# Both exponential factors of a recurrence step from one GpSimd difference, with two relus on ScalarE and no arguments formed on TensorE

**Profiler page.** One profiled execution on the slowest core, in us unless ns is written; L12 is line 12 of the kernel. 1 busy time (PEld: TensorE's weight loads), 2 busy tenths in 40 slices (PEclk: granted clock), 3 DMA queues, 4 the chain that ended last, 5 costly groups with the idle time before them and its releaser, 6 DMA issues.

```text
span 484.2 us, 6803 instructions
## 1 busy us (share of the span) xinstructions
PE 412.4 (85%) x2387; PEld 311.1 (64%) x2395; DVE 384.5 (79%) x806; ACT 256.2 (53%) x387; POOL 276.4 (57%) x280
## 2 busy tenths in 40 slices
PE   5899986768788887888848989999999999999844
PEld 5654443556677666666733958787878787877733
DVE  4779986999999999999738658788878878786562
ACT  1248775543533444434144357575757575758453
POOL 2133530999898889888530354656555565643332
PEclk9999999888988898889966999999999999999896
DMA  8700000000000000000040000101010101000011
GB/s 325 245 4 1 1 2 0 0 1 1 0 0 2 0 1 0 0 1 0 1 165 7 0 1 0 35 1 32 1 35 1 33 1 34 1 29 6 1 34 41
DMA packets 10489, 12.66 MB, mean 26 GB/s; under 512 B 600, under 2 KB 9176, under 8 KB 10456
## 3 DMA queue, kind: packets, MB, share of 16 engines
q1 hardware_dynamic: 9592, 9.77, 6.2%
q10 hardware_dynamic: 864, 2.47, 1.3%
HBM read 8.99 MB, written 3.24 MB: 25 GB/s over the span
## 4 chain that ended last, share of the span: by engine, by line
PE 70%; DVE 15%; ACT 6%; issue 6%; POOL 1%; DMA 1%; ACTq 0%; POOLq 0%; DVEq 0%
PE psum L1191 16%; PE psum L1337 14%; PE psum L1262 10%; PE psum L1253 5%; PE psum L1254 5%; PE psum L1381 3%; PE psum L1341 3%; PE psum L1185 2%; PE psum L1370 2%; PE psum L1291 2%; PE psum L1292 2%; PE psum L1369 2%; DVE arena L738 1%; ACT z L1061 1%; ACT z L1059 1%
## 5 line engine op out<-in xcount | busy, mean ns | idle before, releaser
L1337 PE MATMUL psum<-vf_w,arena 128*128 128x192 f32 x396 | 72.4, 334 | 2.1 <-ACT arena L1096 1.9
L1337 PEld LDWEIGHTS psum<-vf_w,arena 128*128 128x128 f32 x396 | 65.7, 194 | 3.9 <-ACT arena L1096 2.4
L1262 PE MATMUL psum<-arena,id 128*128 128x272 f32 (+1 forms) x240 | 59.2, 394 | 7.0 <-POOL arena L446 5.0
L1253 PE MATMUL psum<-k_all,id 128*128 128x272 f32 (+1 forms) x96 | 37.5, 480 | 27.5 <-DVE arena L738 23.7
L1262 PEld LDWEIGHTS psum<-arena,id 128*128 128x128 f32 x240 | 46.4, 194 | 16.1 <-DVE arena L732 7.7
L1091 ACT ACTIVATE arena<-psum,bias 128x512 f32<-128x512 f32 (+1 forms) x54 | 34.9, 651 | 32.6 <-PE psum L1191 32.6
L1253 PEld LDWEIGHTS psum<-k_all,id 128*128 128x128 f32 x96 | 21.9, 238 | 36.0 <-issue 31.6
L1107 ACT ACTIVATE arena<-psum,col,scale 128x512 f32<-128x512 f32 (+1 forms) x54 | 35.2, 746 | 6.7 <-PE psum L1370 6.7
L483 POOL TENSOR_SCALAR rs<-mv 128x4 f32<-128x4 f32 (+1 forms) x9 | 2.4, 267 | 62.0 <-DVE mv L815 62.0
L433 POOL TENSOR_TENSOR arena<-arena 128x1056 f32<-128x1056 f32 x12 | 23.4, 1947 | 24.0 <-DVE psum L696 24.0
L1254 PE MATMUL psum<-arena,z 128*128 128x272 f32 (+1 forms) x96 | 36.3, 467 | 0.0
(11 more groups left out here) (179 smaller groups left out, 1106.2 us busy)
## 6 DMA issues: line engine op xcount, KB each, us to landing
hid<-txt SPq DMA_DIRECT2D x8, 384.0 KB, 3.7
out<-hid SPq DMA_DIRECT2D x8, 384.0 KB
arena<-kf_src ACTq DMA_DIRECT2D x1, 768.0 KB, 6.9
arena<-w SPq DMA_DIRECT2D x1, 768.0 KB, 5.9
arena<-rows SPq DMA_DIRECT2D x1, 672.0 KB, 4.4
arena<-attn_w ACTq DMA_DIRECT2D x1, 576.0 KB, 4.7
vf_w<-vf_src ACTq DMA_DIRECT2D x1, 576.0 KB, 9.4
arena<-tok_w SPq DMA_DIRECT2D x1, 576.0 KB, 11.2
```

Source lines behind the costliest of these rows:

```text
L1253: pe.matmul(gain[par][:, cols], id32[:], slot(k_all, j)[:, at:at + n], start=True, stop=False)
L1262: mm = pe.matmul(gain[par][:, cols], id32[:], part, start=i == 0, stop=i == 2)
L1337: pe.matmul(ps[:, 0:C], kf[:, g, cols], vf_w[:, g], start=g == 0, stop=g == G - 1)
```

**Timings so far.**

- median of 3: 485.94 us
- profiled execution, time and span: 486.36 us, 484.2 us
- PE busy: 412.4 us (85%)
- DVE busy: 384.5 us (79%)
- ACT busy: 256.2 us (53%)
- POOL busy: 276.4 us (57%)
- mean granted TensorE clock: 0.937 of full

**Computes.**

```python
def _wkv_scan(w, k, v):                      # w = decay / T
    def step(carry, kv):
        a, b, m = carry
        kt, vt = kv
        mm = jnp.maximum(m + w, kt)
        e1 = jnp.exp(m + w - mm)             # "decay" factor
        e2 = jnp.exp(kt - mm)                # "gain" factor
        return ((e1 * a + e2 * vt, e1 * b + e2, mm), (a, b, m))
    ...
# once forward, once backward in time, then
kk = kt + u
M = jnp.maximum(jnp.maximum(mf, mb), kk)
ef, eb, ec = jnp.exp(mf - M), jnp.exp(mb - M), jnp.exp(kk - M)
y = (ef * af + eb * ab + ec * vt) / (ef * bf + eb * bb + ec)
```

**Change tried.** GpSimd's first difference of a slot becomes k minus the exclusive envelope, d = k - m, instead of m - env. With w the decay rate, env = max(m + w, k), so the gain factor is exp(-relu(w - d)) and the decay factor exp(-relu(d - w)). ScalarE takes two relus and two exponentials per slot, where it took two exponentials. The first relu overwrites the envelope, so it waits for GpSimd's second difference as well (`mix_arg`). The 16 matmuls per slot that formed k - env are gone, with the negated identity. ScalarE's order in a round changes: the reciprocal of the previous slot first, the mix exponentials last. VectorE has the same instructions in the rounds.

```diff
             def arguments(j, par):
                 pool.wait_ge(peak_step, j + 1)
                 at_least(pool, sums_a_ready, j - 1)
-                nc.gpsimd.tensor_tensor(halves(decay[par]), excl(env[par]), incl(env[par]), ALU.subtract).then_inc(decay_arg, 1)
+                nc.gpsimd.tensor_tensor(halves(decay[par]), twice(slot(k_all, j)), excl(env[par]), ALU.subtract).then_inc(lead_ready, 1)
...
+            for at, n, tail_ in ((0, B, ""), (B, PAIRS, "_b")):
+                did(V.tensor_scalar(rate[:, 2, at:at + n], vec("decay" + tail_).to_broadcast([P, n]), -1.0 / T, None, ALU.mult))
...
-            V.tensor_scalar(minus_id, id32[:], -1.0, None, ALU.mult).then_inc(edges_ready, 1)
...
             def maxima(j, par):
...
                 at_least(dve, mix_arg, j - 1)
-                at_least(dve, gain_arg, j - 1)
+                at_least(dve, gain_exp, j - 1)
...
             def decays(j, par):
-                act.wait_ge(decay_arg, j + 1)
-                A.activation(decay[par], decay[par], ACT.Exp, bias=rate[:, 0, bass.ds(j, 1)]).then_inc(decay_exp, 1)
+
+                act.wait_ge(lead_ready, j + 1)
+                act.wait_ge(mix_arg, j + 1)
+                A.activation(incl(env[par]), halves(decay[par]), ACT.Relu, bias=rate[:, 0, bass.ds(j, 1)], scale=-1.0).then_inc(gain_bent, 1)
+                A.activation(decay[par], decay[par], ACT.Relu, bias=rate[:, 2, bass.ds(j, 1)]).then_inc(decay_bent, 1)
+                act.wait_ge(decay_bent, j + 1)
+                A.activation(decay[par], decay[par], ACT.Exp, scale=-1.0).then_inc(decay_exp, 1)
...
             def gains(j, par):
-                act.wait_ge(gain_arg, j + 1)
-                A.activation(incl(gain[par]), incl(gain[par]), ACT.Exp).then_inc(gain_exp, 1)
+                act.wait_ge(gain_bent, j + 1)
+                at_least(act, y_scaled, j - 1)
+                A.activation(incl(gain[par]), incl(env[par]), ACT.Exp, scale=-1.0).then_inc(gain_exp, 1)
...
             def wkv_round(j, par):
-                if j + 1 < SLOTS:
-                    decays(j + 1, 1 - par)
                 if j:
                     invert(j - 1, 1 - par)
                 if j + 1 < SLOTS:
-                    mixes(j + 1, 1 - par)
+                    decays(j + 1, 1 - par)
                 if j:
                     correction(j - 1)
                 if j + 1 < SLOTS:
                     gains(j + 1, 1 - par)
+                    mixes(j + 1, 1 - par)
...
-            def gain_arguments(j, par):
-
-                pe.wait_ge(env_ready, j + 1)
-                at_least(pe, den_scaled, j - 1)
-                for i, cols in enumerate(PIECES):
-                    if i == 1:
-                        at_least(pe, y_scaled, j - 1)
-                    at = (cols.start - 1) % T
-                    n = cols.stop - cols.start
-                    pe.matmul(gain[par][:, cols], id32[:], slot(k_all, j)[:, at:at + n], start=True, stop=False)
-                    mm = pe.matmul(gain[par][:, cols], minus_id, env[par][:, cols], start=False, stop=True)
-                mm.then_inc(gain_arg, 1)
-
...
             def wkv_round(j, par):
-                if j + 1 < SLOTS:
-                    gain_arguments(j + 1, 1 - par)
                 sums(j, par)
...
-            gain_arguments(0, 0)
```

More of the change, by code:

```diff
@@ L93, in fusion_kernel @@
         lnw = sb("lnw", [P, 4])
-        rate = sb("rate", [P, 2, SLOTS])
+        rate = sb("rate", [P, 3, SLOTS])
         bias = sb("bias", [P, 16])
@@ L150, in fusion_kernel @@
         near_one, y_near = carve(T), carve(T)
-        inverse, minus_id = (z[:].rearrange("p q n -> p (q n)")[:, a:a + n] for a, n in ((0, T), (T, P)))
+        inverse = z[:].rearrange("p q n -> p (q n)")[:, 0:T]
         own_part = z16[:].rearrange("p a n -> p (a n)").bitcast(F32)[:, 0:T]
@@ L229, in fusion_kernel @@
         env_ready, peak_step, peak_ready, own_arg = (sem(n) for n in ("env_ready", "peak_step", "peak_ready", "own_arg"))
-        decay_arg, gain_arg, mix_arg = sem("decay_arg"), sem("gain_arg"), sem("mix_arg")
+        lead_ready, gain_bent, decay_bent, mix_arg = (sem(n) for n in ("lead_ready", "gain_bent", "decay_bent", "mix_arg"))
         decay_exp, gain_exp, mix_exp = sem("decay_exp"), sem("gain_exp"), sem("mix_exp")
@@ L681, in _ @@
             V.tensor_copy(rate_psum, rate[:, 0]).then_inc(edges_ready, 1)
-            V.tensor_scalar(minus_id, id32[:], -1.0, None, ALU.mult).then_inc(edges_ready, 1)
-            dve.wait_ge(edges_ready, 15)
+            dve.wait_ge(edges_ready, 14)
             def maxima(j, par):
@@ L1077, in _ @@
             act.wait_ge(mlp_split, 4)
+            act.wait_ge(edges_ready, 14)
             act.preload_act_table_set("natural_log_exp_and_others")
@@ L1293, in attention_out @@
                 mm.then_inc(attn_done, 1)
-            pe.wait_ge(edges_ready, 15)
+            pe.wait_ge(edges_ready, 14)
             pe.wait_ge(k_stored, 2 + 2 * B)
```

**Effect.** New time over old: 1.0053, so slower.

The changed kernel takes 487.74 us (median of 17 runs, 486.82 to 491.65); the kernel before takes 485.44 us in the runs beside it. The ratio is 1.0053, with a 95% interval of 1.0032 to 1.0073: about 2.3 us slower. The profiled execution has a span of 485.4 us.

The account below looks back on a forecast made before the run. VectorE, nearly always busy, was taken to bound the recurrence, idled only by a loop through TensorE: 7.1 - 1.0 = 6.1 us gained, 2.9 us lost at the start, net 3.2 us, so 482.8 us, range 478.5 to 489.

Parts of the forecast that it names:

- What bounds the recurrence: Recurrence: VectorE nearly always busy, idled by gain arguments, sums, reciprocal and quotient in a loop; at most 7.1 us can go.
- The start: Before the first weighted scan: GpSimd's second difference, then four ScalarE passes, make it begin about 2.9 us later.
- The length of the sums: Sums of a slot on TensorE: about 7.1 us instead of 5.4, just fitting before VectorE's quotient; 1 us of waits kept.
- the forecast gain: VectorE's waits in the recurrence: 7.1 us that can go, less 1.0 kept for longer sums, 6.1 us gained.
- The collision of GpSimd and VectorE: Not priced: the prediction said VectorE and GpSimd keep their work, with no term for operations of theirs that overlap.
- The last slots: Drain of the last slot, where no arguments were formed: 4.4 us of VectorE's 11.5 us of waits stay.
- The other side: Clock low through most sums, some 8.5 us; VectorE waits over 1 us in ten rounds: about 493 us; slower by over 0.5%: 0.21.

**Why the prediction was wrong.**

**The main cause.** Taking the argument matmuls away left TensorE idle just before the sums of each slot, its clock was at the low level when they began, and the longer sums took back what the shorter loop gave. In the changed kernel TensorE idles 4.7 us before most sums, the granted clock is 0.50 when the sums of slots 0 to 10 begin and stays there for 3 to 6 us of them, its mean from 103 to 229 us is 0.77 instead of 0.91, and the same 240 sum matmuls are busy for 84.2 us instead of 59.2. In the kernel before, the low stretches fell mostly on the argument matmuls (0.50 from 109.5 to 112.5 us, for instance), and the 16 first sum matmuls behind them took 3.69 us.

Two changes of different kinds to the changed kernel show it. With the idle time filled by matmuls that nothing reads, the clock was 0.99 and the time from the first weighted scan of slot 0 to that of slot 10 was 121.6 us instead of 126.1. With a third of the sum matmuls left out, at a clock of 0.72, it was 120.2 us, and the kernel took 481.5 us. Filled after the sums of all slots but the last two, the kernel took 484.4 us.

So the rounds gained nothing (125.9 us before, 126.1 after), the start cost 3.0 us and the last slots 1.4: 4.7 us in the profiled executions, of which 2.8 us were hidden by a shorter stretch behind the recurrence and 0.7 us by the part ahead of it. By the medians the kernel came out 2.3 us slower, at 487.7 us, where 482.8 was predicted. That it lies so near the kernel before is partly luck: the 2.8 us come from a stretch whose code is the same.

**What bounds the recurrence: right.** The prediction said that VectorE is nearly always busy and idles only for a loop through TensorE, worth at most 7.1 us. Where the sums were short, ten slots took 4.3 to 5.7 us less than before, and in the rounds at most one quotient waited, for 0.4 to 0.6 us.

**The start: right.** It charged 2.9 us, because GpSimd's second difference and four ScalarE passes now precede the first weighted scan. The trace shows 12.25 us from the first maximum scan to that scan, against 9.21: 3.0 us. With the wait for the second difference taken away in slot 0 it was 9.99 us, and no later wait took that back.

**The length of the sums: the step that failed.** The prediction took about 7.1 us for the sums of a slot, from one instance after an idle time of 4.96 us (5.46 us for 16 matmuls), said that this just fits before VectorE reaches the quotient, and kept 1 us of the waits for it. In the changed kernel the sums of slots 0 to 10 last 7.1 to 8.6 us from the first matmul to the end of the last, 8.2 us or more in six of them, and in the rounds they cost the whole of the forecast gain. In that instance the clock was still at 1.00 when the sums began at 98.70; it fell at about 99.0, stood at 0.50 until 102.4 and was at 1.00 again for the rest. So only 3.4 us of these sums ran low. In the changed kernel the sums of one slot began at 112.90, for instance, with the clock low already, and it rose at 118.1: 5.2 us ran low. The instance showed a clock that falls after the start, and the change made one that is low from the start. The Trainium skill, "TensorE: Matmul & The Clock Gate", section "What's actually happening", says that a gate sets the clock by recent activity, that 1.2 GHz belongs to the idle and 2.4 GHz to the busy state, and that the point of the rise varies; the trace agrees, with sums that start low after 4.7 us of idle time, a first group of 16 matmuls between 5.28 and 6.81 us, and single sum matmuls of 518 ns in the mean instead of 394.

**The collision of GpSimd and VectorE: missing from the sum.** The prediction said that VectorE keeps its work, and it does, but one operation got longer: the maximum of the forward and the backward envelope (the peak maximum), from 10.0 to 15.6 us over the 12 slots. It reads two SBUF tensors. Alone it took 0.72 us; when a GpSimd operation that had begun before it ran on beside it for 0.3 us or more, it ended 0.57 us after that one's end, so after 1.47 us in seven of the twelve slots. The kernel before has the case too, in slots 1 and 2, where it took 1.75 and 1.07 us. What moved GpSimd onto it is a late operation on ScalarE, the correction of the reciprocal, which GpSimd's division waits for and which stands behind the reciprocal, two relus and an exponential. The long sums add to it: with the idle time filled, or a third of the sums left out, the peak maximum took 0.92 to 0.97 us in all but the first rounds. The Trainium skill, "GPSIMD Engine Reference", section "Key points", says that GpSimd shares its SBUF interfaces with VectorE and contends with VectorE instructions that have two SBUF inputs; the trace agrees, with 0.72 against 1.47 us.

**Two delays that hide each other.** With the correction moved ahead of the relus the peak maximum took 0.72 us in most rounds, but VectorE's waits for the reciprocal grew from 1.2 to 5.7 us, and slots 0 to 10 still took 125.2 us (the kernel 486.4 us, 1.3 us less). So the long sums hold the round with or without the collision. Filling the idle time and moving the correction were not tried together. GpSimd's first difference takes 2.24 us where it took 1.95, but it does not hold the round: with the old operands the kernel was no faster (489.3 us), and GpSimd waited 9.1 us for the correction instead of 6.3.

**The last slots.** The prediction kept only the drain of the last slot, 4.4 us. But in the last slots VectorE has no maxima of later slots to do while it waits, so long sums show in full: 3.52 us before the last quotient but one, 0.59 before.

**The other side.** The prediction's strongest way to a slower kernel was a clock that stays low through most of the sums, stretching them to 8.5 us and making VectorE wait over 1 us before the quotient in ten rounds, 493 us in all. The clock and the length were right for the longer half of the slots, but the wait was not: in the rounds VectorE waited before the quotient three times, 0.3 to 0.5 us each and 1.2 us in all. The long sums showed instead through the peak maximum and in the last slots, and 493 us was too high by 5 us.

**What stays open.** From the end of the recurrence the code is the same in all kernels, and yet the profiled executions take 234.0 to 237.0 us for it: 236.9 before and 234.1 after. The granted clock (us, TensorE busy, clock, DMA share, GB/s) some 12 to 16 us behind the recurrence, in the kernel before and in the changed kernel:

```profile
259.00:263.00 4.00, 4.00 (x11) 0.52 0.00 0
```

```profile
263.00:267.00 4.00, 4.00 (x15) 0.75 0.00 0
```

The kernels with 234 us have 0.74 to 0.82 there, the others 0.52 to 0.65. Laid beside each other from the end of the recurrence, the changed kernel is 1.1 us ahead after this stretch and keeps just that until 209 us behind the recurrence. The other 1.7 us come between 209 and 217 us: there the clock of the kernel before is at 0.50 from about 457.3 to 460.6, on matmuls that the changed kernel does at 1.00 (460 to 463). So both parts lie where the clock differs. The executions of one kernel differ in the same way: of 23 executions of the kernel before, the ten with a mean clock of 0.941 have spans of 482.0 to 483.1 us, the eight with 0.934 spans of 484.6 to 485.9. That the clock is the cause, and what sets its moments, was not tried.

**What to carry to other kernels.**

In this kernel, work taken off TensorE was only a gain where what stayed still kept its clock up, or was short enough at the low level. So price the remaining matmuls at the lower level, over several instances and not one, and look at the granted clock within an instance before taking its duration as a price. A nearly full engine (here VectorE with 11.7 us of work in a round of 12.6) can lose as much to an operation that overlaps with GpSimd as to a wait, and removing one then shows the other. Count the fill and the drain of a pipeline by themselves, since nothing hides them.

**What the runs showed of the hardware that was not expected.**

The peak maximum with both inputs in SBUF does not run slower beside a GpSimd operation that began before it but behaves as if it waited for that operation's end: it ended 0.56 to 0.58 us behind it whether that made it short (0.87 us in all) or long (1.47, 1.75 and 2.02 us). Where the GpSimd operation ended within 0.1 us of the maximum's start it kept its 0.72 us. It goes the other way too: in the first round of the changed kernel GpSimd's difference at line 443 began while the peak maximum was running, and took 1.59 us where it takes 1.13 elsewhere. And adding 14 matmuls that nothing reads to each of ten rounds made the kernel 3.3 us faster than without them.
